# A gated delta-rule tower on one core: the recurrence's opening reordered, key norms before query norms, and stores counted by chunk

**Trace summary.** One profiled execution on the slowest core, in us unless ns is written; L12 is line 12 of the kernel. 1 busy time (PEld: TensorE's weight loads), 2 busy tenths in 40 slices (PEclk: granted clock), 3 DMA queues, 4 the chain that ended last, 5 costly groups with the idle time before them and its releaser, 6 DMA issues. The chain is left out here.

```text
span 4039.9 us, 63192 instructions
## 1 busy us (share of the span) xinstructions
PE 3681.0 (91%) x15663; PEld 2373.0 (59%) x15663; DVE 3291.2 (81%) x4512; ACT 2104.9 (52%) x4289; POOL 2330.0 (58%) x2899
## 2 busy tenths in 40 slices
PE   8994999999999999729999999999999999998598
PEld 7883565655556565415555555555555555565487
DVE  5554577767777676769999999999999999997597
ACT  2211666666666666644445544445545545444464
POOL 5521333232333323228888888888888888765463
PEclk9996999999999999969999999999999999999799
DMA  3321143343433434350011110111101111201784
GB/s 108 117 73 61 49 79 80 68 90 65 79 80 71 88 64 79 71 135 24 23 42 31 36 36 21 48 35 31 42 19 44 31 42 32 30 0 15 229 289 165
DMA packets 651718, 275.04 MB, mean 68 GB/s; under 512 B 549089, under 2 KB 589682, under 8 KB 651634
## 3 DMA queue, kind: packets, MB, share of 16 engines
q1 hardware_dynamic: 638834, 253.17, 24.8%
q10 hardware_dynamic: 8704, 16.78, 1.5%
q0 software_dynamic: 4096, 4.20, 0.6%
HBM read 137.75 MB, written 136.32 MB: 68 GB/s over the span
## 5 line engine op out<-in xcount | busy, mean ns | idle before, releaser
L1286 ACT ACTIVATE scan_S<-scan_S,scan_alpha 128x256 f32<-128x256 f32 x2048 | 790.1, 448 | 863.2 <-DVE scan_Sq L1353 628.3
L1209 POOL TENSOR_TENSOR scan_uk<-scan_u,scan_qk 128x512 f32<-128x512 f32 x1024 | 1106.7, 1102 | 84.4 <-POOL scan_u L1199 79.4
L1463 PE MATMUL scan_S<-scan_uk,scan_ident 128*128 128x512 f32 x2048 | 1026.4, 616 | 93.2 <-POOL scan_uk L1209 60.5
L1475 PEld LDWEIGHTS scan_p_o<-scan_Sq,scan_ident 128*128 128x128 f32 x4096 | 778.9, 190 | 322.9 <-issue 243.1
L1475 PE MATMUL scan_p_o<-scan_Sq,scan_ident 128*128 128x256 f32 x4096 | 967.5, 379 | 0.0
L1343 DVE TENSOR_TENSOR scan_Sk<-scan_S,scan_qk 128x1024 f32<-128x1024 f32 x512 | 626.2, 1223 | 29.5 <-PE scan_S L1463 24.8
L1463 PEld LDWEIGHTS scan_S<-scan_uk,scan_ident 128*128 128x128 f32 x2048 | 344.4, 189 | 513.0 <-POOL scan_uk L1209 408.6
L1347 DVE TENSOR_REDUCE scan_r<-scan_Sk 128x64 f32<-128x1024 f32 x512 | 627.0, 1225 | 19.6 <-issue 1.1
L1353 DVE TENSOR_TENSOR scan_Sq<-scan_S,scan_qk 128x1024 f32<-128x1024 f32 x512 | 621.3, 1214 | 2.0 <-PE scan_S L1463 2.0
L924 PE MATMUL lay_p_y<-lay_w,lay_hid 128*128 128x256 f32 x2048 | 457.2, 381 | 33.0 <-ACT lay_hid L829 33.0
L924 PEld LDWEIGHTS lay_p_y<-lay_w,lay_hid 128*128 128x128 f32 x2048 | 384.1, 190 | 98.3 <-issue 45.9
(11 more groups left out here) (211 smaller groups left out, 4621.0 us busy)
## 6 DMA issues: line engine op xcount, KB each, us to landing
scratch_qkv<-lay_conv_out SPq DMA_DIRECT2D x384, 128.0 KB, 3.4
scan_qk<-scratch_qkv SPq DMA_DIRECT2D x128, 256.0 KB, 2.8
scratch_residual<-emb_x SPq DMA_DIRECT2D x64, 256.0 KB, 2.0
lay_res<-scratch_residual ACTq DMA_DIRECT2D x32, 512.0 KB, 4.5
scratch_hidden<-lay_h SPq DMA_DIRECT2D x32, 512.0 KB, 3.7
scratch_gate<-lay_gate SPq DMA_DIRECT2D x32, 512.0 KB, 4.6
scan_v<-scratch_qkv SPq DMA_DIRECT2D x64, 256.0 KB, 3.7
scratch_o<-scan_o SPq DMA_DIRECT2D x64, 256.0 KB, 4.6
```

The source lines that it names most:

```text
L1209: nc.gpsimd.tensor_tensor(uk[x][:, gs], us, over_d(1, slot, at, t), ALU.mult).then_inc(uk_ready[x], 1)
L1286: last = nc.scalar.activation(S[x][:, g], S[x][:, g], ACT.Copy, scale=alpha[:, x * GC + g, bass.ds(n, 1)])
L1463: last = nc.tensor.matmul(S[x][:, bank * 2:bank * 2 + 2].rearrange("p g e d -> p (g e d)"), ident[:], uk[x][:, bank * 2:bank * 2 + 2].rear ...
L1475: last = nc.tensor.matmul(p_o[slot][:, 0:2 * G * DH], ident[:], Sq[:, slot, e].rearrange("p t g d -> p (t g d)"), start=(e == 0), stop=(e ...
```

**Old kernel.**

- time, median of 3 runs: 4044.07 us (4042.59 to 4044.13)
- the profiled execution's own time: 4041.8 us
- its span: 4039.9 us
- TensorE busy: 3681.0 us (91%)
- VectorE busy: 3291.2 us (81%)
- GpSimd busy: 2330.0 us (58%)
- ScalarE busy: 2104.9 us (52%)
- mean granted TensorE clock: 0.971

**Reference program.**

```python
q = silu(conv(x @ Wq + bq, q_conv)).reshape(B, S, h, d)   # k and v alike
q = q / (norm(q, axis=-1) + 1e-06)
k = k / (norm(k, axis=-1) + 1e-06)
alpha, beta = sigmoid(x @ Wa + ba), sigmoid(x @ Wb + bb)
def step(S, (q_t, k_t, v_t, a, b)):
    Sk = einsum('bhde,bhe->bhd', S, k_t)
    S = a * S + b * einsum('bhd,bhe->bhde', v_t - a * Sk, k_t)
    return S, einsum('bhde,bhe->bhd', S, q_t)
outs = scan(step, zeros, (q, k, v, alpha, beta))          # 256 steps
```

**Change tried.** In the layers the stores of each of the six chunks get a semaphore of their own, and VectorE waits before each chunk for that chunk's two stores of the pass before. In the recurrence's opening the first tile is loaded keys first, then queries, then values. GpSimd squares the keys and VectorE sums those alone; norm, root and inverse are then of half the size; the keys of the second half of the groups are scaled after the first half's first product and reduction. ScalarE squares the queries; TensorE sums them by sixteen multiplications with the identity, queued ahead of the first state update; the root and the inverse of them come in the first two steps. GpSimd scales the values of the second half of the groups after the first update of the first half.

```diff
-        conv_stored, gate_stored, ab_stored = s.sem("conv_stored"), s.sem("gate_stored"), s.sem("ab_stored")
+        conv_stored, gate_stored, ab_stored = s.sems("conv_stored", NQ), s.sem("gate_stored"), s.sem("ab_stored")
...
                             dst = d["qkv"][kind, :, bass.ds(i * 2 + bb, 1), hf * P:(hf + 1) * P, :]
                             sp.dma_start(dst.rearrange("k a p t -> p (k a) t"),
                                          conv_out[:, n, bb * T:(bb + 1) * T].rearrange("p (k t) -> p k t", t=TB))\
-                                .then_inc(conv_stored, 16)
+                                .then_inc(conv_stored[n], 16)
 
                 turns(sp, [(store_qkv, 3), (store_gates, 2), (store_hidden, 1)], NP)
-                sp.wait_ge(conv_stored, stored_to(2 * NP * NQ))
+                for n in range(NQ):
+                    sp.wait_ge(conv_stored[n], stored_to(2 * NP))
...
                         dve.wait_ge(pre_ready, done(u))
-                        if n == 0:
-                            dve.wait_ge(conv_stored, stored_to(i * (2 * NQ)))
+                        dve.wait_ge(conv_stored[n], stored_to(i * 2))
                         for k in range(KC):
                             tap = KC - 1 - k
...
-        first_loaded, group_loaded = s.sems("first_loaded", G), s.sem("group_loaded")
+        k_loaded, v_loaded, q_loaded, group_loaded = s.sems("k_loaded", G), s.sems("v_loaded", G), s.sems("q_loaded", G), s.sem("group_loaded")
+        k_squared, q_squared, q_summed, q_rooted, q_inverted = (s.sem("k_squared"), s.sem("q_squared"), s.sem("q_summed"),
+                                                                s.sem("q_rooted"), s.sem("q_inverted"))
...
-        first_factor = Sq[:, 0].rearrange("p e t g d -> p (e t g d)")[:, 4 * G * 2 * TB:4 * G * 2 * TB + G * TB]\
-            .rearrange("p (g t) -> p g t", g=G)
-        early = Sq[:, 0].rearrange("p e t g d -> p (e t g d)")[:, 0:4 * G * 2 * TB]\
-            .rearrange("p (n g k t) -> p n g k t", n=4, g=G, k=2)
+        early = Sq[:, 0].rearrange("p e t g d -> p (e t g d)")[:, 0:5 * G * TB].rearrange("p (n g t) -> p n g t", n=5, g=G)
+        early_q = Sq[:, 1].rearrange("p e t g d -> p (e t g d)")[:, G * T:G * T + 2 * G * TB].rearrange("p (n g t) -> p n g t", n=2, g=G)
+        first_factor = early[:, 4]
...
-                def load_first(g):
-
-                    for kind in range(3):
-                        src = d["qkv"][kind, 0, g * (B // G):(g + 1) * (B // G)].rearrange("b (h e) t -> (b h) (e t)", h=NH)
-                        dst = qk[:, 0, kind, g] if kind < 2 else v[:, 0, g]
-                        sp.dma_start(dst.rearrange("p e t -> p (e t)"), src).then_inc(first_loaded[g], 16)
+                def load_first(kind, g, landed):
+
+                    src = d["qkv"][kind, 0, g * (B // G):(g + 1) * (B // G)].rearrange("b (h e) t -> (b h) (e t)", h=NH)
+                    dst = qk[:, 0, kind, g] if kind < 2 else v[:, 0, g]
+                    sp.dma_start(dst.rearrange("p e t -> p (e t)"), src).then_inc(landed[g], 16)
...
-                for g in range(G):
-                    load_first(g)
+                for kind, landed in ((1, k_loaded), (0, q_loaded), (2, v_loaded)):
+                    for g in range(G):
+                        load_first(kind, g, landed)
                 tile(0, 0, False)
...
                 pool.wait_ge(loaded, 32)
+                for g in range(G):
+                    pool.wait_ge(k_loaded[g], 16)
+                    nc.gpsimd.tensor_tensor(o[:, 1, g], qk[:, 0, 1, g], qk[:, 0, 1, g], ALU.mult).then_inc(k_squared, 1)
                 pool.wait_ge(ab_ready, 2)
+
+                def scale_first(x):
+                    for g in range(x * GC, (x + 1) * GC):
+                        pool.wait_ge(v_loaded[g], 16)
+                        scale_v(0, g, 0)
...
                         for x in range(2):
                             if isinstance(sg, int) and st == 0:
 
+                                if isinstance(tb, int) and tb == 0 and x == 1:
+                                    scale_first(1)
                                 pool.wait_ge(v_scaled, done(tb * G + (x + 1) * GC - 1))
                                 pool.wait_ge(k_scaled, done(tb * G + (x + 1) * GC - 1))
                             difference(x, n, t, slot)
...
-                for g in range(G):
-                    pool.wait_ge(first_loaded[g], 48)
-                    scale_v(0, g, 0)
-                pool.wait_ge(k_scaled, done(G - 1))
+                scale_first(0)
                 tiles(pool, segment)
...
+                for sm in (squared, inv_kept):
+                    act.sem_inc(sm, G)
...
+                        if isinstance(tb, int) and tb == 0 and isinstance(sg, int) and sg == 0 and st == 0:
+
+                            act.wait_ge(q_summed, 1)
+                            nc.scalar.activation(early_q[:, 0].rearrange("p g t -> p (g t)"), p_o[1][:, 0:G * TB], ACT.Sqrt).then_inc(q_rooted, 1)
...
-                for g in range(G):
-                    act.wait_ge(first_loaded[g], 48)
-                    for kind in range(2):
-                        last = nc.scalar.activation(o[:, kind, g], qk[:, 0, kind, g], ACT.Square)
-                    last.then_inc(squared, 1)
-                act.wait_ge(ab_mixed, 2)
-                nc.scalar.activation(v_scale[:], over_alpha, ACT.Sqrt).then_inc(ab_ready, 1)
-                nc.scalar.activation(k_scale[:], k_scale[:], ACT.Sqrt).then_inc(ab_ready, 1)
+                def square_q(gs):
+                    for g in gs:
+                        act.wait_ge(q_loaded[g], 16)
+                        nc.scalar.activation(o[:, 0, g], qk[:, 0, 0, g], ACT.Square).then_inc(q_squared, 1)
+
+                square_q(range(GC))
                 act.wait_ge(summed, done(G - 1))
                 nc.scalar.activation(early[:, 1], early[:, 0], ACT.Sqrt).then_inc(rooted, G)
-                act.wait_ge(inverted, done(G - 1))
-                nc.scalar.activation(inv_q[:, 0], early[:, 3, :, 0], ACT.Copy).then_inc(inv_kept, G)
+                act.wait_ge(ab_mixed, 2)
+                nc.scalar.activation(k_scale[:], k_scale[:], ACT.Sqrt).then_inc(ab_ready, 1)
+                nc.scalar.activation(v_scale[:], over_alpha, ACT.Sqrt).then_inc(ab_ready, 1)
+                square_q(range(GC, G))
                 tiles(act, segment)
...
+                                if isinstance(tb, int) and tb == 0 and x == 1:
+                                    scale_first_k(1)
                                 dve.wait_ge(k_scaled, done(tb * G + (x + 1) * GC - 1))
                             by_k(x, n, t, slot)
                             reduce(x, n)
                             if before or st > 0:
                                 m, m_slot, m_t = last_step(tb, sg, st, slot)
                                 if isinstance(tb, int) and tb == 0 and opening and st == 1 and x == 0:
-
-                                    dve.wait_ge(inv_kept, done(G - 1))
+                                    invert_first_q()
                                 by_q(x, m, m_t, m_slot, (st - 1) % SEG // 2, (st - 1) % 2, tb * PAIRS + sg * 2 + (st - 1) // 2)
...
-                    if g == G // 2:
+                    if g == GC:
...
-                    dve.wait_ge(squared, done(g))
-                    nc.vector.tensor_reduce(early[:, 0, g], o[:, :, g].rearrange("p k e t -> p k t e"), AX.X, ALU.add).then_inc(summed, 1)
+                    dve.wait_ge(k_squared, g + 1)
+                    nc.vector.tensor_reduce(early[:, 0, g], o[:, 1, g].rearrange("p e t -> p t e"), AX.X, ALU.add).then_inc(summed, 1)
                 dve.wait_ge(rooted, done(G - 1))
                 nc.vector.tensor_scalar(early[:, 2], early[:, 1], 1e-6, None, ALU.add).then_inc(first_step, 1)
                 dve.wait_ge(first_step, 1)
                 nc.vector.reciprocal(early[:, 3], early[:, 2]).then_inc(inverted, G)
                 dve.wait_ge(inverted, done(G - 1))
-                dve.wait_ge(ab_ready, 2)
-                nc.vector.tensor_tensor(first_factor, early[:, 3, :, 1], k_scale[:, :, 0:TB], ALU.mult).then_inc(first_step, 1)
+                dve.wait_ge(ab_ready, 1)
+                nc.vector.tensor_tensor(first_factor, early[:, 3], k_scale[:, :, 0:TB], ALU.mult).then_inc(first_step, 1)
                 dve.wait_ge(first_step, 2)
-                for x in range(2):
+
+                def scale_first_k(x):
                     nc.vector.tensor_tensor(qk[:, 0, 1, groups(x)], qk[:, 0, 1, groups(x)],
                                             first_factor[:, groups(x)].rearrange("p g (a t) -> p g a t", a=1).broadcast_to([P, GC, DH, TB]),
                                             ALU.mult).then_inc(k_scaled, GC)
+
+                def invert_first_q():
+
+                    dve.wait_ge(q_rooted, 1)
+                    nc.vector.tensor_scalar(early_q[:, 1], early_q[:, 0], 1e-6, None, ALU.add).then_inc(first_step, 1)
```

(11 more changed lines are left out.)

**Effect.** The kernel needs nearly the same time, 0.29% less.

With the change the kernel takes 4031.8 us (median of 9 runs, 4027.86 to 4034.2); the kernel before took 4042.61 us beside it (9 runs, 4040.32 to 4045.1). The ratio is 0.9971, 95% interval 0.9961 to 0.9981: 10.8 us by the medians, 11.7 us by the ratio, with an interval of about 7.7 to 15.8 us. The profiled execution has a span of 4032.2 us.

A forecast was written before the change was run, and what follows sets the result against it. The prediction took a chain through VectorE and the stores at the seam between layers and recurrence as the bound: 6 us from the stores plus 9 us net from the opening, together 15 us, giving 4029 us, range 4023 to 4037.

The forecast's parts named there:

- the convolution of the last pass starts 9 us earlier: Last pass of the layers: counting stores by chunk starts the convolution about 9 us earlier; 6 us gained at the last store.
- SyncE's pace of twelve stores (10.38 us): End of the layers: after the gates, until about 1731.4, twelve stores need 10.38 us; last issued near 1742, not 1748.4.
- the first step starts 16 us earlier: Recurrence's opening: half-size sums save 7.4 and 3.7 us, inverse and addition 2.2 us, one moved scaling 2.7 us.
- 7 us of that are given back: Recurrence's first steps: moved scaling 2.7 us, queries' addition and inverse 2.2 us, longer VectorE idle about 2 us; 9 us net.
- a longer idle of VectorE at the second step: Second step of the recurrence: VectorE's idle of 2.86 us grows by about 2 us through TensorE's sum.
- TensorE's sum (10 us): Ahead of the first state update: 32 records of half the columns, up to 13 us at low clock, taken as 10 us.
- the strongest counter-case: Layers' passes: added waits (register operation 40 ns, wait 21 ns) are exposed, costing 20 us; with low-clock sum about 4053 us.

**Why the prediction was right, and where its steps were off.**

The main cause: the seam between layers and recurrence was a chain of VectorE and stores, and the change shortens it at both ends: VectorE no longer waits in the last pass until all twelve stores have landed, and ahead of the first step it sums and inverts the norms of the keys alone. From the layers' last transposition to the recurrence's first transfer it took 35.2 us in place of 41.6 us, and from there to the first output 81.9 us in place of 89.7 us. Each end was tried alone: with the stores counted by chunk alone the kernel took 0.9986 of its time before, with the recurrence's new opening alone 0.9989, and with both 0.9971.

The forecast was 15 us and 4029 us; 4031.8 us were measured, 10.8 us less by the medians and 11.7 us by the ratio (7.7 to 15.8 us), so the times alone do not tell 15 us from this. In part the time came out so near by luck: the forecast counts from 4044.07 us, and the kernel before took 4042.61 us beside the kernel after. The two ends make 14.1 us in the traces. Behind them, from the first output to the last, the recurrence took 1888.9 us after and 1885.3 us before; but that stretch scatters, with 1884.2 to 1889.9 us in six traces with the new recurrence and 1885.3 and 1886.0 us in two with the old one.

- The forecast said: the convolution of the last pass starts 9 us earlier, but the gates go first and SyncE's pace of twelve stores (10.38 us) then limits it, so 6 us are gained. The trace shows just that: VectorE's wait fell from 13.06 to 2.88 us, the twelve stores then took 9.72 us with no gap, and the stretch from the last transposition to the recurrence's first transfer fell by 6.4 us (7.4 us with the layers' part alone).
- It said: the first step starts 16 us earlier, by four half-size sums that fall into the wait for the sigmoids, four more at half size, a half-size inverse and one scaling moved. Measured 15.3 us. One loss was not in the sum: ScalarE's loading of its table (1.28 us) now stands between the last sum and the root, and VectorE waits 1.82 us for the root in place of 0.76 us.
- It said: 7 us of that are given back, 2.7 by the moved scaling, 2.2 by the queries' inverse, and 2 by a longer idle of VectorE at the second step, because TensorE's sum (10 us) stands ahead of the first update. Measured 7.6 us: the scaling 3.1 us, the queries' addition of 1e-6 and inverse 2.1 us, and VectorE's waits 2.4 us more (3.70 in place of 2.86 us at the second step of the first half of the states, 1.89 us anew at that of the second half, and 0.34 us gone in the fourth step). The sum took 9.51 us, as estimated. But the sum as the reason is the step that failed, and that its 2 us came out near the measured waits was luck. With fifteen of its sixteen multiplications left out, VectorE's products by k in the second step (of the first and the second half) and the first output came at 45.5, 52.9 and 81.9 us after the recurrence's first transfer, in place of 45.3, 52.9 and 81.9 us. GpSimd had been missed: it scales the first half's values until 4.3 us after the reduction was ready (1783.7 to 1788.0 us), and the second half's after that. With these scalings left out alone the two products came at 45.2 and 50.8 us, with the sum and the scalings left out at 43.3 and 48.9 us. So the scalings hold the second half's step by about 2 us, and for the first half's the sum and the scalings run side by side and either hides the other. These are single traces; with one and the same opening the two products differ by up to 0.6 us.
- The sum costs nothing that shows by itself also because TensorE is at the higher clock behind it. Its first 4.7 us ran at a granted clock of 0.50 (1.2 GHz), the rest at 0.99 (2.4 GHz), and the state's update behind it took 1.88 us at 0.99. With the sum cut to one multiplication TensorE stood idle for 6.59 us ahead of the update, which started 1.7 us sooner but took 3.78 us at a clock of 0.50, and so ended 0.2 us later. With the values left unscaled it was the same: the update of both halves took 3.60 us behind the whole sum, at a clock of 1.00, and 6.76 us behind one multiplication, at 0.54.
- It gave as the strongest counter-case that the waits added in every pass are exposed and cost up to 20 us. They cost nothing that shows: with one wait per pass put back inside the loop the kernel measured 0.9970, and the passes took 1290.1 us beside 1291.2 us. The wait ahead of a chunk's first operation does read 50 in place of 21 ns; it disappears in the scatter of the passes, about 2 us (1288.2 and 1290.3 us with the layers as before). Nor did each added wait bring a register operation, as that counter-case had it: the trace has 28 for the stores' count, one for each pass, as before.
- Not foreseen: in the recurrence VectorE stands still twice, 484 us apart, with no releaser in the profile ("issue"; one part of one pause is put down to VectorE's own operation before). In the two traces with the old recurrence the pause is 2.2 to 2.5 us (in two parts, 1.20 to 1.41 and 0.96 to 1.13 us); in all six traces with the new one it is 3.35 to 3.81 us. That is 2.3 us more in the two turns together, as much as the mean of the stretch from the first output to the last grew (2.2 us). Whether the kernel's time pays for it is not shown: of all eight traces, the one with one wait for each pass has the long pauses (3.61 and 3.35 us) and still the shortest stretch (1884.2 us). The distance is that of two tiles, the body of the loop over tiles, so the pause is read as its turn back. Why the new code makes it longer was not tried and stays open.

VectorE's pauses at the first turn: idle ahead of the line, in the waits of VectorE, the kernel before:

```profile
DVE scan_Sk L1343 <- issue: 1.3, 1, 1.3
DVE scan_r L1347 <- issue: 1.1, 1, 1.1
```

and the kernel after:

```profile
DVE scan_Sk L1357 <- issue: 3.7, 1, 3.7
```

The Trainium skill, "Runtime: NRT & Kernel Launch", section "Instruction fetch mechanics", says that a taken branch whose target is not in the current window of instructions makes the engine wait for a transfer of the target page. The pause fits that, and the traces show transfers of instructions there. In each of the eight, five packets of the kind "instruction", 8 KB each, start within 6 us around each pause, the first at most 0.9 us ahead of it, and only about five more in the rest of a turn. The DMA transfers from 2505 to 2515 us in the kernel after, around its first pause (2507.6 to 2511.3 us), are these alone:

```profile
DMA packets 5, 0.04 MB, mean 4 GB/s; under 512 B 0, under 2 KB 0, under 8 KB 0
...
q14 instruction: 5, 0.04, 1.3%
```

Which engine's instructions they carry, the profile does not say.

**What to carry to other kernels.**

Where stages meet at a barrier, look for waits that count a whole batch (here 12 stores) where the first piece would do: only the last pass paid for it, and the cure cost the other passes nothing that shows. Work moved behind the first step of a chain is not gone: half of the 15.3 us came back within the first steps, by the moved work itself and by engines that now worked side by side ahead of the same step. Before an engine is blamed for that, take it out alone and together with its neighbour, since one may hide the other, and choose a mark that scatters less than the effect. A block of TensorE work ahead of the chain may repay its time by the clock that the work behind it then runs at.

**What the runs showed of the hardware.**

- VectorE and GpSimd slowed each other when both read two operands from SBUF. Four scalings of values took 8.22 us on GpSimd while VectorE scaled keys and 4.94 us when VectorE mostly waited. One by one the four took 2.49, 1.26, 1.26 and 3.31 us: the first and the last ran into VectorE's two scalings of keys, the others beside its product and reduction. VectorE's second scaling took 3.28 us beside them and 2.28 us when they were left out. In that run GpSimd's difference, 0.34 us elsewhere, took 2.23 us, from 1784.03 to 1786.26, and ended 0.2 us behind VectorE's scaling (1783.78 to 1786.06). The Trainium skill, "SBUF — State Buffer", section "SBUF: two separate sides", says that a VectorE operation with two SBUF inputs and a GpSimd operation that reads SBUF exclude each other at a shared pair of ports: the one that starts first has it for its whole instruction, and the other is blocked. The 2.23 us agree.
- TensorE's low clock shows in the length of a record: four records of the state's update took 3.78 us at a granted clock of 0.50 and 1.88 us at 0.99.
- A wait on a semaphore against a register read 21 ns where it stood alone ahead of a chunk's first operation and 50 ns with one more before it, without an effect on the passes that shows: they took 1289.9 to 1291.2 us in five traces with the added waits and 1288.2 to 1290.3 us in three without.
